# A mixture of experts with its gate written in tanh, and one square root for a rotary front instead of three

### Which function is being tuned?

```python
# first attention: 16 query heads and 4 key heads of 16
rms = norm(x, axis=-1) / sqrt(16)
q = rotate(w * (x / (rms + 1e-6)))          # k in the same way
att = 50 * tanh((q @ k.T / sqrt(16)) / 50); att = softmax(causal(att)); y = att @ v

# last feed-forward: 8 experts of width 176, the best two for each token, and a shared one of 704
def silu_and_mul(gu): return silu(gu[:, :i]) * gu[:, i:]       # i = half the width
shared = silu_and_mul(x @ shared_gate_up_w.T) @ shared_down_w.T * sigmoid(x @ shared_gate_w.T)
routing_weights, selected = top_k(softmax(x @ gate_w.T), 2)
for e in range(8):
    w_e = where(selected == e, routing_weights, 0).sum(-1)
    combined += w_e[:, None] * (silu_and_mul(x @ w13[e].T) @ w2[e].T)
out = shared + combined
```

### What does the change do?

The experts' silu becomes `tanh(g / 2)` on ScalarE and `(tanh + 1) * g` on VectorE, which is twice silu; the factor of a half goes into the routing shares. The bank of the gate is free once VectorE has read it (`opened`). The sums of the three rotation chunks are followed by one scaling, one root and one inverse for all, and the two normalisations of VectorE come behind them.

```diff
@@ NormRope.vector
-            nc.vector.tensor_scalar(R[:, a:e, :], R[:, a:e, :], 1.0 / 16, 0.0, ALU.mult,
-                                    ALU.add).then_inc(self.ss_done, 1)
-
-        def inverse(i):
-            a, e = self.CHUNKS[i]
-            dve.wait_ge(self.root_done, i + 1)
-            links(nc.vector.tensor_scalar(R[:, a:e, :], R[:, a:e, :], 1e-6, None, ALU.add))
-            nc.vector.reciprocal(R[:, a:e, :], R[:, a:e, :]).then_inc(self.scaled, 1)
 
         for i, (a, e) in enumerate(self.CHUNKS):
             yield self.when(i)
             sums(i)
-            if i < 2:
+            if i == 2:
+                nc.vector.tensor_scalar(R[:, :, :], R[:, :, :], 1.0 / 16, 0.0, ALU.mult,
+                                        ALU.add).then_inc(self.ss_done, 1)
+            else:
                 yield from self.rotate(nc.vector, links, a, e, i + 0.1)
-            yield self.when(i + 0.8)
-            inverse(i)
-            if i < 2:
-                yield self.when(i + 0.9)
-                dve.wait_ge(self.scaled, i + 1)
-                self.normalise(nc.vector, a, e).then_inc(self.normed, 1)
+        yield self.when(2.2)
+        dve.wait_ge(self.root_done, 1)
+        links(nc.vector.tensor_scalar(R[:, :, :], R[:, :, :], 1e-6, None, ALU.add))
+        nc.vector.reciprocal(R[:, :, :], R[:, :, :]).then_inc(self.scaled, 1)
+        for i, (a, e) in enumerate(self.CHUNKS[0:2]):
+            yield self.when(2.3 + 0.1 * i)
+            dve.wait_ge(self.scaled, 1)
+            self.normalise(nc.vector, a, e).then_inc(self.normed, 1)
@@ NormRope.scalar
-        for i, (a, e) in enumerate(self.CHUNKS):
-            yield self.when(i)
-            act.wait_ge(self.ss_done, i + 1)
-            self.nc.scalar.activation(self.R[:, a:e, :], self.R[:, a:e, :], ACT.Sqrt).then_inc(self.root_done, 1)
+        yield self.when(2.1)
+        act.wait_ge(self.ss_done, 1)
+        self.nc.scalar.activation(self.R[:, :, :], self.R[:, :, :], ACT.Sqrt).then_inc(self.root_done, 1)
@@ Experts.tensor (in hidden, and the same in down)
-                    pe.wait_ge(self.up_done if self.small(n - 1) else self.gate_done, n)
+                    pe.wait_ge(self.up_done if self.small(n - 1) else self.opened, n)
@@ Experts.scalar
                     nc.scalar.activation(self.GTT[:, h * CH:(h + 1) * CH], self.acc[h][0:NE, :],
-                                         ACT.Copy).then_inc(self.gates_out, 1)
+                                         ACT.Copy, scale=0.5).then_inc(self.gates_out, 1)
...
-            nc.scalar.activation(G[n % self.SLOTS][0:r, :], self.pg[0:r, :], ACT.Silu).then_inc(self.gate_done, 1)
+            nc.scalar.activation(G[n % self.SLOTS][0:r, :], self.pg[0:r, :], ACT.Tanh,
+                                 scale=0.5).then_inc(self.gate_done, 1)
@@ Experts.vector
-            rlinks(nc.vector.tensor_scalar(E1[:, :, 0], LG[:, :, 8], 1.0, None, ALU.add))
+            rlinks(nc.vector.tensor_scalar(E1[:, :, 0], LG[:, :, 8], 1.0, 2.0, ALU.add, ALU.mult))
...
+        def opening(n):
+            dve.wait_ge(self.gate_done, n + 1)
+            r = self.rows(n)
+            g = self.G[n % self.SLOTS][0:r, :]
+            nc.vector.scalar_tensor_tensor(g, g, 1.0, self.pg[0:r, :], ALU.add, ALU.mult).then_inc(self.opened, 1)
+
         def gate(n):
             k, j, kind, i, u, a, e = self.flat[n]
-            dve.wait_ge(self.gate_done, n + 1)
             r = self.rows(n)
             g = self.G[n % self.SLOTS][0:r, :]
+            dve.wait_ge(self.opened, n + 1)
...
             elif step[0] == "u":
+                yield self.when(x)
+                opening(n)
                 yield self.when(x + 1)
                 gate(n)
```

More of the change, by code:

```diff
@@ L980, in gpsimd @@
         yield self.when(2.9)
-        pool.wait_ge(self.scaled, 3)
+        pool.wait_ge(self.scaled, 1)
         self.normalise(nc.gpsimd, a, e).then_inc(self.p_normed, 1)
@@ L2364, in __init__ @@
         self.gates, self.out, self.next_x, self.shared = gates, out, next_x, shared
-        self.gate_made = S("gate_made")
+        self.gate_made, self.opened = S("gate_made"), S("opened")
         self.hidden_made, self.gate_done, self.weighted, self.up_done, self.high_done, self.split = (
@@ L2550, in down @@
                 n = upto[min(k + 1, len(self.steps) - 1)]
-                pe.wait_ge(self.up_done if i or self.small(n - 1) else self.gate_done, n)
+                pe.wait_ge(self.up_done if i or self.small(n - 1) else self.opened, n)
             if k and i % 2 == 0:
@@ L2664, in vector @@
         shares_used = [0, 0]
-        def gate(n):
-            k, j, kind, i, u, a, e = self.flat[n]
+        def opening(n):
             dve.wait_ge(self.gate_done, n + 1)
@@ L2670, in gate @@
             g = self.G[n % self.SLOTS][0:r, :]
+            nc.vector.scalar_tensor_tensor(g, g, 1.0, self.pg[0:r, :], ALU.add, ALU.mult).then_inc(self.opened, 1)
+        def gate(n):
+            k, j, kind, i, u, a, e = self.flat[n]
+            r = self.rows(n)
+            g = self.G[n % self.SLOTS][0:r, :]
+            dve.wait_ge(self.opened, n + 1)
             if kind == "e":
```

### Where does the old version spend its time?

The page is one execution under the profiler, slowest core; times in us unless marked ns, Lnnn a source line. Parts: engine busy times, 40 slices in busy tenths (PEclk is TensorE's granted clock), DMA queues, the critical chain, the costliest instruction groups (busy, mean ns, idle before and its releaser), DMA issues. The chain is left out here.

```text
span 4322.8 us, 80660 instructions
## 1 busy us (share of the span) xinstructions
PE 3502.6 (81%) x31208; PEld 2510.0 (58%) x31314; DVE 2306.0 (53%) x5418; ACT 2186.2 (51%) x3305; POOL 790.7 (18%) x1208
## 2 busy tenths in 40 slices
PE   0678979697887888969788788897978778797898
PEld 0455756476665565646666566564655557565677
DVE  5326558554334566755433455766443364585645
ACT  1683236344886324634588533463558842265331
POOL 3300112103220102120322010212032102121112
PEclk9898989798998898979899889897999989898899
DMA  8001000101111100010110100001012120001012
GB/s 311 1 21 59 6 1 1 52 2 37 63 37 41 59 6 1 1 52 2 52 59 27 65 34 6 2 3 51 1 52 69 34 80 6 1 2 42 1 52 93
DMA packets 52145, 160.29 MB, mean 37 GB/s; under 512 B 7719, under 2 KB 9129, under 8 KB 47177
## 3 DMA queue, kind: packets, MB, share of 16 engines
q1 hardware_dynamic: 51784, 155.41, 10.0%
HBM read 132.71 MB, written 22.68 MB: 36 GB/s over the span
## 5 line engine op out<-in xcount | busy, mean ns | idle before, releaser
L725 DVE TENSOR_REDUCE a_MX<-a_S 128x1 f32<-128x512 f32 (+2 forms) x864 | 452.4, 553 | 111.4 <-PE a_S L546 64.2
L669 ACT ACTIVATE a_P<-a_S 128x1024 f32<-128x1024 f32 (+1 forms) x360 | 336.8, 938 | 333.8 <-PE a_O L580 161.2
L542 PE MATMUL a_S<-a_KT,a_QT 96*128 96x512 bf16 (+2 forms) x864 | 304.5, 362 | 30.0 <-DVE a_MX L725 17.1
L516 PE MATMUL a_S<-a_QT,a_KT 99*128 99x128 bf16 (+6 forms) x1680 | 314.7, 281 | 0.5 <-ACT a_P L669 0.5
L1273 ACT ACTIVATE next_a_P<-next_bank 128x1024 f32<-128x1024 f32 (+1 forms) x240 | 224.2, 934 | 125.6 <-PE next_bank L1201 108.3
L580 PE MATMUL a_O<-a_P,a_Vh 128*32 128x128 f32 (+1 forms) x5184 | 263.7, 279 | 0.1
L1280 ACT ACTIVATE next_a_P<-next_a_P 128x1024 f32<-128x1024 f32 (+1 forms) x240 | 231.9, 967 | 0.9
L2622 POOL TENSOR_TENSOR h_hl<-h_g,h_hh 128x512 fp32r<-128x512 f32 (+1 forms) x102 | 130.9, 1285 | 508.8 <-DVE h_hh L119 508.8
L1225 PE MATMUL next_bank<-next_a_P,next_a_Vh 128*32 128x128 f32 x3456 | 150.6, 290 | 83.8 <-ACT next_a_P L1280 83.6
L580 PEld LDWEIGHTS a_O<-a_P,a_Vh 128*32 128x32 f32 (+1 forms) x5184 | 173.1, 118 | 46.5 <-issue 26.3
L1482 ACT ACTIVATE c_rs<-c_mv,eps 128x1 f32<-128x1 f32 x168 | 49.4, 294 | 283.1 <-DVE c_mv L1442 280.0
(11 more groups left out here) (1135 smaller groups left out, 10116.5 us busy)
## 6 DMA issues: line engine op xcount, KB each, us to landing
h_shares<-gates SPq DMA_DIRECT2D x48, 256.0 KB, 4.3
f3uph<-cut_wup_h SPq DMA_DIRECT2D x12, 768.0 KB, 5.6
f3upl<-cut_wup_l SPq DMA_DIRECT2D x12, 768.0 KB, 7.0
f_w0f<-tern_w0f SPq DMA_DIRECT2D x6, 1024.0 KB, 6.4
f3dnh<-cut_wdn_h SPq DMA_DIRECT2D x15, 384.0 KB, 3.3
f3dnl<-cut_wdn_l SPq DMA_DIRECT2D x15, 384.0 KB, 4.3
X<-in_x SPq DMA_DIRECT2D x8, 512.0 KB, 3.6
out_tokens<-X SPq DMA_DIRECT2D x8, 512.0 KB, 2.6
```

The lines of the kernel that those rows point to most:

```text
L516: last = nc.tensor.matmul(dst, KT[0:r, u if kper else 0, j, kb * P:(kb + 1) * P], QT[0:r, u, j, qb * P:(qb + w) * P], start=first, stop=en ...
L542: last = nc.tensor.matmul(dst, QT[0:ROWS, u, 0, qb * P:(qb + 1) * P], KT[0:ROWS, u if kper else 0, 0, a * P:e * P], start=True, stop=(e <= ...
L669: nc.scalar.activation(Pb[(u * NS + s) % NPB][:, 0:w], src[:, 0:w], ACT.Exp, scale=50.0 if cap else scale).then_inc(exp_done, 1)
L725: nc.vector.tensor_reduce(MX[:, qb, (a // 4):(a // 4) + 1], S1[(u * NC + ci) % 2][:, 0:(e - a) * P], AX.X, ALU.max).then_inc(mx_taken, 1)
```

### How fast was the old version?

| | |
|---|---|
| time, median of 3 runs | 4332.54 us (4320.91 to 4345.43) |
| the profiled execution, time and span | 4324.66 us, 4322.8 us |
| PE busy | 3502.6 us, 81% |
| PE weight loads | 2510.0 us, 58% |
| VectorE (DVE) busy | 2306.0 us, 53% |
| ScalarE (ACT) busy | 2186.2 us, 51% |
| GpSimd (POOL) busy | 790.7 us, 18% |
| mean granted TensorE clock | 0.911 of full speed |

### What was expected?

In the woven stretches PE and ACT hand work back and forth, neither full; without the loads PE alone sets the pace. 4332 - 88 + 7 + 4 = 4255 us, between 4212 and 4302 us.

### Faster or slower?

Faster: a run takes 1.6% less time than it did.

| | before | after |
|---|---|---|
| time, median | 4331.92 us (4 runs, 4320.91 to 4345.43) | 4264.36 us (4 runs, 4257.56 to 4268.30) |
| ratio | | 0.9839 (95% interval 0.9812 to 0.9866) |
| the profiled execution, time and span | 4324.66 us, 4322.8 us | 4260.94 us, 4258.8 us |
| PE busy | 3502.6 us, 81% | 3523.8 us, 83% |
| DVE busy | 2306.0 us, 53% | 2382.2 us, 56% |

The account below looks back on a forecast made before the run.

Parts of the forecast that it names:

- What the gain is: Woven stretches: silu throws out the table tanh and exp share; nearly all of 170 loads go, 218 us of ACT.
- what PE idled for ScalarE: 83.6 us before the product with the probabilities and 33.0 us before the gate's product, about 117 us.
- The size of the gain: Three quarters of about 117 us of PE's idling come back, 88 us; the rest stays as latency.
- the gate's new step: Woven stretches: the gate's step shrinks from 1.28 + 0.60 us to 0.60 + 0.69 us, so nothing is lost.
- The last experts: Last batch, no loads between gates: tanh and the VectorE operation cost some 0.2 us for each of 34 gates, 7 us.
- The single root: One root for three moves two normalisations behind the last chunk: up to 1 us in each of four fronts, 4 us.
- The strongest way to a slower kernel: VectorE waits in order for tanh, holding back copies and bank: 1.2 us at each of 136 gates, 4410 us; slower 0.04.

### Why was the prediction right?

**What the gain is: right.** The prediction said that silu and the pair of tanh and exp throw out each other's table, 170 loads of 1.28 us, and that ScalarE was as much the pacemaker of the woven stretches as PE. Replacing silu by tanh and nothing else took 102.7 us off (4335.98 to 4233.26 us), and bringing silu back while keeping all else of the experts' part made the kernel 4402.4 us, 138 us slower than with tanh (4264.7). This is the main cause of the measured gain: 173 table loads, 222 us of ScalarE, are gone, and three woven stretches shrank from 1004.6 to 924.0 us.

**Why 222 us of ScalarE give only 67.6 us: right in kind.** The prediction counted what PE idled for ScalarE, about 117 us, and not the loads. ScalarE lost 75 us of work in each woven stretch, the stretch 27.9 us; ScalarE's idle time before the attention's tanh rose from 125.6 to 237.9 us, and PE's busy share from 82% to 88%. What PE still waits for in a stretch is less ScalarE's exponential (6.1 us) than VectorE's new operation (10.9 us) and its copy of the attention's output (5.3 us).

**The size of the gain: errors that cancel.** Three quarters of the 117 us, 88 us, were to come back, and the added VectorE operation was to cost nothing in the woven stretches. The measured net there is 80.6 us, but not in this way, so that the forecast of 4255 us lies within 10 us of the measured 4264 us is in part luck. Without the operation the woven stretches fall by 111 us, from 1004.6 to 893.4 (3 x 297.8): about as much as the 117 us, though those two waits themselves fell only from 116.6 to 40.7 us (83.6 to 39.5 for the exponential, 33.0 to 1.2 for the gate). Some 22 us of them lay behind the experts, where no silu throws a table out, and could not come back (20.5 us are still there after); the prediction had counted them in. Waits that were put down to others fell with the rest (the first down product of a bank from 28.3 to 6.3 us, of which only 8.8 us had been put down to ScalarE). And the operation costs 32 us in the woven stretches (308.5 us on average against 297.8). The step that failed is the one that held the gate's new step, 0.60 us of tanh and 0.69 us of VectorE, against the old one, 1.28 us of load and 0.60 us of silu, and found nothing lost: the load's 1.28 us had been counted as gain already, so the operation's price must be taken against 0.60 us, what the step is without it. After, PE waits 16.7 us before gate products and 16.2 us before down products for this operation, and 16.0 us for VectorE's copy of the attention's output (6.6 us without the operation); with three roots kept, in the same time, the down products waited only 3.4 us, so the waits tell where the price may lie and not its parts. A run that let ScalarE free the gate's bank and kept the operation was no faster (4265.5 us, where the kernel before took 4333.4 us), but its operation took longer, so how the 32 us divide between the bank's later release and VectorE's longer queue stays open.

**The last experts: right.** 7 us were forecast for 34 gates; 7.2 us were measured (166.2 to 173.4 us). With tanh alone this piece took 166.2 us, so the operation is what costs it: PE's weight loads wait 11.2 us for it there at the gate's bank, and before the change they waited 0.4 us at that bank.

**The single root: not borne out where it was to cost, and too small to tell in the time.** 4 us of cost were forecast for the two normalisations that moved back. The root alone gave a median 4.9 us higher, a ratio of 1.0012 with an interval (0.9998 to 1.0026) that takes in no change at all, and its three woven stretches were 1.2 us shorter than before. In the front that stands by itself the first tanh of the attention began at 150.9 us after and at 151.0 us before, so nothing was lost there; what covers the later normalisations is not shown.

**The strongest way to a slower kernel did not come about, but its mechanism is real.** VectorE standing in order before the new operation was to cost 1.2 us at each of 136 gates. With tanh the operation cost 31.5 us in all, 0.23 us per gate. With silu kept, where the wait for ScalarE includes a load, the same operation cost 66 us and made the kernel slower by 1.5%: PE waited 48.0 us for the operation at the gate's bank and 39.9 us for VectorE's copy of the attention's output.

**What the prediction had no term for.** The untouched code between the woven stretches took 12.5 us more in the profile of after. The gain isn't needed for that: with the single root alone, which is as slow as before, the same code took 2177.7 us. Over seven profiles of seven kernels it took 2163.2 to 2182.3 us, longer where its granted clock was lower (0.89 in a 722.2 us piece, 0.87 in a 731.9 us one). Whether the edits themselves lower the clock stays open: over the whole span the four runs with tanh alone had 0.902 to 0.904, the 13 of the kernel before on the same chip 0.905 to 0.911.

### What carries over to other kernels?

Where two streams of work are woven on ScalarE, look at the ACT_TABLE_LOAD groups first: a function outside the others' table can cost two loads of 1.28 us at each alternation, as silu did here, and a form in a function that shares their table can be worth the extra operation, if the other engines wait for ScalarE at all. Price the removal by what the other engine idles for it inside the stretch where the loads stand (here 95 us before the two products named, and 111 us came back), and price an added operation against the chain without it, not against the chain that it replaces. When two parts of a change pull against each other, run each alone: here -103 and +31 us made up one plain -71 (4335.98 to 4264.74 us).

### What did the runs show of the hardware?

Each load of a table on ScalarE took 1283 ns, and in the stretch of trace shown nothing stands around one: in the first woven stretch before, an exponential ended at 1203.53 us, the load began at 1203.55 and silu at 1204.84 us. The Trainium skill, "ScalarE: Activation LUTs", section "Table sets: the hidden batching unit", says that tables come in named sets and that the set of exp also holds tanh. The traces agree: of the 240 pairs of tanh and exp in the woven attention of after, none has a load between them. The same page, section "What ACT_TABLE_LOAD costs", gives about 1283 ns for a load, which the trace shows too, and 1380 ns more for a drain; no such pause stands around the loads quoted here, where a switch cost about half of the page's total.

VectorE's operations with both inputs in SBUF were stretched by GpSimd. In a run in which the new operation took both inputs from SBUF, 0.69 us alone, it took 0.97 to 1.58 us in the 12 cases in the last experts in which it began while a GpSimd operation ran, and 0.68 or 0.69 us in the 6 in which GpSimd began second and in all 16 without one; with the second input in PSUM it took 0.68 or 0.69 us in all 34, of which 18 began while a GpSimd operation ran. One that began 0.25 us after a subtraction on GpSimd ended 0.54 us after it, and a subtraction that began within such a VectorE operation took 1.67 us instead of 1.29. The Trainium skill, "SBUF — State Buffer", section "Who interferes with whom", says that a VectorE instruction with two SBUF inputs contends with a GpSimd instruction that reads SBUF, and one with at most one SBUF input, outside its two-port modes, does not. The runs agree with both halves.

The granted clock of the same code is not the same in each execution. Over the whole span it was 0.905 to 0.911 in 13 runs of the kernel before on one chip, the slowest at 4342.1 us and the fastest at 4324.4 us. The piece between the first two woven stretches took 722.2 us at 0.89 before and 730.0 us at 0.88 after, with equal VectorE work (427.2 us). Differences of some 10 us between single profiles of this kernel can't be told from it.
